# A one-core transformer tower: attention with each image's own keys, the empty slot buffer written in eighteen transfers, and the experts' second product in high and low parts

## The chip, the cores and the metric

The kernel runs on one core of a Trainium2 chip. The metric is device time in microseconds (us) for one execution; lower is better. The kernel before was timed in three runs: 384.33, 384.05 and 383.83 us, median 384.05.

## What is computed

One layer over 64 images of 36 tokens each (2304 tokens, 192 features). Cut to what matters:

```python
h = patchify(x) @ W.T + b                       # embedding, 768 -> 192
a = layernorm(h)
q, k, v = silu(a @ Wq), silu(a @ Wk), silu(a @ Wv)       # 12 heads of 16
decay = where(n >= m, exp(log_slope * (n - m)), 0)       # within an image
out = einsum(einsum(q, k) * decay, v)                    # no softmax
h = h + layernorm((out * sigmoid(a @ Wg1 @ Wg2)) @ Wo, ln_w, ln_b)
z = layernorm(h)
top 2 of 8 experts for each token, 720 slots an expert, slots in token order
# each expert, on its own rows zb (w13: 192 -> 2 x 512, w2: 512 -> 192)
y = zb + (silu(g) * u) @ w2.T,   g, u = rmsnorm(zb) * norm_w @ w13.T
h = h + sum over the two experts of weight * y
```

## The kernel before

Five engines run programs of their own and meet at semaphores. There are four stages.

**Embedding** (0 to 48 us): TensorE multiplies 18 tiles of 128 tokens by the patch weights (`embed`, L1025), VectorE normalizes them (`norm_round`), and TensorE turns them into `xnT`, features on partitions.

**Attention and routing** (48 to 195 us): a loop over 32 blocks (`NBLK`) of two images, 72 tokens each (`BLK`). The order of the work is written out by hand in each engine's program. On TensorE, block n is: `energy(n)` (L1094: keys times queries for both images at once, a 72x72 square a head of which VectorE's mask keeps the two 36x36 squares on the diagonal); the items of `items_of(n)`, that is `values(n+1)` (L1085) and one or two projections for the next four blocks (`proj` L1062, `gates` L1079); the output projection of finished token tiles (`project_out` L1120); and `attention(n)` (L1107). Items go through a ring of two PSUM banks (`ps_ring`) that ScalarE empties, counted by `ring_full` and `ring_taken`. On VectorE, block n is `mask_out(n)` (L796), then routing work of earlier tiles (`out_norm`, `tops`, `counts`, `places`), then `gate_mul(n)` (L802), which `attention(n+1)` waits for.

GpSimd sends the token rows to their slots: `scatter(t)` (L477) is two indirect transfers a tile, placed at blocks 12 to 31 by `SCATTER_AT` and, for the last four tiles, behind the loop. The slot buffer in DRAM must first hold zeros: SyncE writes them as one transfer right after the tiles are loaded (L380), and the padding rows of the output as a second (L383). `load_weights` of the first expert follows on the same queue.

**Eight experts** (195 to 370 us): for each, TensorE runs `hidden` (L1219), `turn_rows` of the next expert (L1207) and `ffn` (L1239). `hidden` has eight steps (two halves of the slots, four blocks of 128 hidden units); a step is nine pairs of products in the type float32r, each operand split in a high and a low part (`w_hi_s`, `w_lo_s`, `z_hi_s`, `z_lo_s`), gate and up side by side in the two halves of the array's rows. A step's sums go to ScalarE (`silus`, L671) and VectorE (`products`, L986), and step s may begin when product s-2 is made (L1226). `ffn` multiplies `act_h` by `w2` in plain float32:

```python
for c in range(HC):
    mm = pe.matmul(ps_y[j % 2][0:SP_, 0:D], act_h[:, c, j * SP_:(j + 1) * SP_],
                   w2_s[u][:, c, :], start=(c == 0), stop=(c == HC - 1))
```

ScalarE weighs the result (`weigh`, L677) and GpSimd adds its rows to the output (`add_rows`, L501). Between its `silus`, ScalarE rounds the next expert's weights (`w_hi_out`, L665) and VectorE makes their low parts (`w_lo_out`, L951); between the two halves of `ffn`, they split the next expert's rows (`z_hi_out` L654, `z_lo_out` L956), with two instructions each, since the last 64 features are also wanted on the other half of the partitions.

## Time and profile before

| | |
|---|---|
| median of three runs | 384.05 us |
| the profiled execution's own time | 383.64 us |
| its span (first to last instruction) | 381.8 us |
| TensorE matmul busy | 351.5 us, 92% |
| TensorE weight load busy | 300.7 us, 79% |
| VectorE busy | 201.6 us, 53% |
| ScalarE busy | 179.5 us, 47% |
| GpSimd busy | 148.0 us, 39% |
| granted TensorE clock, mean | 0.975 of full speed |

The page gives for each engine its busy time, cuts the span in 40 slices with the clock that TensorE was granted and the share of the DMA engines in use, and follows the chain of work that ended last back to the start. A busy matmul engine is not one at its peak: a product's record lasts longer than the time it keeps the next one waiting, so the distance from one record to the next counts, and it is read from the chain or from the starts.

### The profile page before, as it was taken

The numbers are of one execution on the slowest core, as the hardware profiler recorded it, in microseconds if no ns is written. First come the engines' busy times: TensorE is split into PE (matmuls) and PEld (weight loads), VectorE is DVE, ScalarE is ACT, GpSimd is POOL, SyncE is SP. The second block draws the span as 40 slices with busy tenths as digits, with TensorE's granted clock in tenths as the row PEclk, the third lists the DMA queues.
The fourth block names the chain that finished last, engine by engine and source line by source line (L and its number), as shares of the span: only waits on it lengthen the run. The fifth ranks groups of instructions, "written<-read, shape, count | busy, mean of one in ns | idle before, by whom it ended". The sixth has DMA issues, their size and how long they took to land.

```text
span 381.8 us, 9816 instructions
## 1 busy us (share of the span) xinstructions
PE 351.5 (92%) x3486; PEld 300.7 (79%) x3489; DVE 201.6 (53%) x644; ACT 179.5 (47%) x460; POOL 148.0 (39%) x144
## 2 busy tenths in 40 slices
PE   4899999999999999994699999999999999999960
PEld 4799967767766676672259999999999999999950
DVE  0455656265585657678836545463555544453210
ACT  0151062445556656635454655555555646544220
POOL 3001075010174272377700361808163452708441
PEclk9999999999999999998699999999999999999995
DMA  6955796000010110111177473745645464604221
GB/s 208 282 160 174 293 370 153 2 2 2 2 56 33 54 62 16 64 65 55 64 202 216 94 150 86 146 99 86 134 54 136 92 139 91 90 1 46 24 29 19
DMA packets 28915, 38.66 MB, mean 101 GB/s; under 512 B 4339, under 2 KB 19987, under 8 KB 28883
## 3 DMA queue, kind: packets, MB, share of 16 engines
q1 hardware_dynamic: 17695, 28.98, 26.2%
q0 software_dynamic: 8640, 8.06, 13.5%
q10 hardware_dynamic: 2548, 1.19, 1.3%
q8 instruction: 20, 0.33, 0.4%
q14 instruction: 12, 0.10, 0.1%
HBM read 23.00 MB, written 15.22 MB: 100 GB/s over the span
## 4 chain that ended last, share of the span: by engine, by line
PE 87%; DMA 3%; DVE 3%; issue 2%; POOL 1%; ACT 1%; SPq 0%; POOLq 0%; DVEq 0%
PE bank L1234 24%; PE trio L1246 16%; PE bank L1033 9%; PE bank L1066 8%; PE bank L1088 6%; PE trio L1103 5%; PE bank L1114 5%; PE bank L1216 3%; PE bank L1082 3%; DMA hold<-xT 2%; PE bank L1129 2%; PE bank L1130 2%; PE trio L1175 2%; PE trio L1043 1%; DMA slots<-zrow,slot_at 1%
## 5 line engine op out<-in xcount | busy, mean ns | idle before, releaser
L508 POOL DMA_INDIRECT out<-hold,si x48 | 76.0, 1584 | 107.3 <-ACT hold L682 98.1
L1246 PE MATMUL trio<-w_s,hold 128*120 128x192 f32 x384 | 65.2, 326 | 1.1 <-DVE hold L993 1.1
L1234 PE MATMUL bank<-z_hi_s,w_hi_s 64*128 64x360 f32 x192 | 63.0, 328 | 0.5 <-DVE z_lo_s L964 0.3
L1246 PEld LDWEIGHTS trio<-w_s,hold 128*120 128x120 f32 x384 | 61.8, 183 | 1.6 <-DVE hold L993 1.4
L1234 PE MATMUL bank<-z_lo_s,w_hi_s 64*128 64x360 f32 x192 | 62.1, 323 | 0.0
L1234 PE MATMUL bank<-z_hi_s,w_lo_s 64*128 64x360 f32 x192 | 62.0, 323 | 0.0
L675 ACT ACTIVATE hold<-bank 128x360 f32<-128x360 f32 x64 | 30.2, 472 | 54.2 <-PE bank L1234 54.2
L1033 PE MATMUL bank<-wT_s,hold 128*128 128x192 f32 x216 | 39.4, 344 | 6.3 <-DMA hold<-xT 6.3
L1033 PEld LDWEIGHTS bank<-wT_s,hold 128*128 128x128 f32 x216 | 37.8, 202 | 6.8 <-issue 4.9
L481 POOL DMA_INDIRECT slots<-zrow,slot_at x36 | 36.4, 1010 | 10.7 <-issue 9.4
L1234 PEld LDWEIGHTS bank<-z_hi_s,w_hi_s 64*128 64x128 f32 x192 | 35.3, 184 | 3.2 <-issue 2.6
L799 DVE TENSOR_TENSOR ed<-trio,decay 72x864 f32<-72x864 f32 x32 | 33.7, 1052 | 7.6 <-PE trio L1103 7.6
L993 DVE TENSOR_TENSOR hold<-hold,bank 128x360 f32<-128x360 f32 x32 | 16.9, 529 | 36.8 <-ACT hold L675 36.7
L1234 PEld LDWEIGHTS bank<-z_hi_s,w_lo_s 64*128 64x128 f32 x192 | 35.4, 185 | 0.0
L1234 PEld LDWEIGHTS bank<-z_lo_s,w_hi_s 64*128 64x128 f32 x192 | 35.3, 184 | 0.0
L682 ACT ACTIVATE hold<-trio,wslot 120x192 f32<-120x192 f32 x48 | 20.2, 421 | 27.0 <-PE trio L1246 26.7
L1235 PE MATMUL bank<-z_hi_s,w_hi_s 64*128 64x360 f32 x96 | 32.0, 333 | 0.0
L1235 PE MATMUL trio<-z_lo_s,w_hi_s 64*128 64x360 f32 x96 | 31.1, 323 | 0.0
L1235 PE MATMUL bank<-z_lo_s,w_hi_s 64*128 64x360 f32 x96 | 31.0, 323 | 0.0
L1235 PE MATMUL trio<-z_hi_s,w_lo_s 64*128 64x360 f32 x96 | 31.0, 323 | 0.0
L1235 PE MATMUL trio<-z_hi_s,w_hi_s 64*128 64x360 f32 x96 | 31.0, 323 | 0.0
L1235 PE MATMUL bank<-z_hi_s,w_lo_s 64*128 64x360 f32 x96 | 31.0, 323 | 0.0
(152 smaller groups left out, 740.4 us busy)
## 6 DMA issues: line engine op xcount, KB each, us to landing
hold<-xT SPq DMA_DIRECT2D x18, 384.0 KB, 3.2
slots<-zin SPq DMA_DIRECT2D x1, 4728.0 KB, 15.6
zin<-slots SPq DMA_DIRECT2D x16, 277.0 KB, 4.9
w_r<-w13T SPq DMA_DIRECT2D x8, 384.0 KB, 4.6
w_s<-w2T SPq DMA_DIRECT2D x8, 384.0 KB, 4.8
w_r<-w13T SPq DMA_DIRECT2D x8, 256.0 KB, 4.8
out<-h SPq DMA_DIRECT2D x3, 384.0 KB, 2.8
w_r<-w13T SPq DMA_DIRECT2D x8, 128.0 KB, 4.7
```

Source lines behind the costliest of these rows:

```text
L481: pool.indirect_dma_start(out=slots, in_=zrow[:, t, :], in_offset=None, out_offset=bass.IndirectOffsetOnAxis(ap=slot_at[:, t, k:k + 1], ax ...
L508: pool.indirect_dma_start(out=out, in_=yo[u][:, j, :], in_offset=None, out_offset=bass.IndirectOffsetOnAxis(ap=si[u][:, j:j + 1], axis=0), ...
L675: act.activation(silu_g[s % 2], ps_g[s % 2][:, 0:MOV], ACT.Silu).then_inc(silu_ready, 1)
L682: act.activation(yo[u][:, j, :], ps_y[j % 2][0:SP_, 0:D], ACT.Copy, scale=wslot[u][:, j:j + 1]).then_inc(y_ready, 1)
L799: dve.tensor_tensor(ed[:, :, :, :], trio[0:BLK, :, 0:4 * BLK].rearrange("p j (f n) -> p f j n", f=2), decay_v, ALU.mult).then_inc(ed_ready, 1)
L1033: mm = pe.matmul(ps_h[u][:, 0:D], xt[u][:, k, :], wT_s[:, k, :], start=(k == 0), stop=(k == KC - 1))
L1066: mm = pe.matmul(out_[0:M, 0:CHUNK], weights(k), xnT[:, k, c * CHUNK:(c + 1) * CHUNK], start=(k == 0), stop=(k == 1))
L1088: mm = pe.matmul(out_[0:BLK, 0:D], xnT[:, k, n * BLK:(n + 1) * BLK], wv_s[:, k, :], start=(k == 0), stop=(k == 1))
L1103: mm = pe.matmul(trio[0:BLK, j, f * 2 * BLK:(f + 1) * 2 * BLK], kT[c % 2][f][rows_, cols], qm[c % 2][f][rows_, :, cols], start=True, stop= ...
L1234: mm_g = pe.matmul(ps_g[s % 2][:, 0:MOV], w[lower, c, mine], z[lower, c, cols], **ends)
L1235: mm_u = pe.matmul(ps_u[s % 2][:, 0:MOV], w[upper, c, mine], z[upper, c, cols], **ends)
L1246: mm = pe.matmul(ps_y[j % 2][0:SP_, 0:D], act_h[:, c, j * SP_:(j + 1) * SP_], w2_s[u][:, c, :], start=(c == 0), stop=(c == HC - 1))
```

## The change

- **Each image with its own keys.** Every energy and attention product is made once for each image, on half the columns: image 0's keys on partitions 0 to 63, image 1's from 64 on. The decay table, `ed` and the mask have half the elements; the attention sums lie in two banks (`duo`), so `gate_mul` takes two instructions; `values` writes the two images to the two halves of the partitions; `gates` runs over all 112 rows, with zeros above. `ranks` (the slot numbers' running counts) becomes an item of the ring, copied out by ScalarE.
- **The buffer filled in eighteen transfers.** The zeros go out in sixteen pieces and the padding in two, each held back until `ring_taken` has reached its number (2, 3, 5, ... 30); the first expert's weights wait for 36 to 42. `scatter` waits for all sixteen.
- **The experts' second product in parts.** `products` writes to `act_f`; ScalarE rounds it (`a_hi_out`), VectorE takes the rest (`a_lo_out`). `w2` is rounded (`w2_hi_out`) and its rest taken (`w2_lo_out`). `ffn` then makes two float32r products for each c: high part times both parts of `w2` (384 columns), low part times the high part (192 columns). The two halves of the sum are joined by ScalarE (`weigh`) and VectorE (`add_up`). The sums of `ffn` now lie in the banks of `hidden`. The copy of the last 64 features becomes one ScalarE instruction over both parts (`z_move`).

```diff
         def items_of(n):
             values = (("v", n + 1),) if n + 1 < NBLK else ()
+            if n in PLACE_AT:
+                values = (("r", PLACE_AT[n]),) + values
...
+            for i in range(2 * FILLS):
+                sp.wait_ge(ring_taken, 2 + 5 * i // 3)
+                part = slice(i % 2 * P // 2, (i % 2 + 1) * P // 2)
+                sp.dma_start(empty_rows[part, i // 2, :], ...).then_inc(slots_clear, 16)
...
+            def z_move(e, i):
+                act.wait_ge(z_split, 4 * e + i + 1)
+                act.activation(z_x[other, :, 2, cols], z_x[mine, :, i % 2, cols].bitcast(F32), ACT.Copy).then_inc(z_moved, 1)
...
+            def a_hi_out(e, s):
+                act.wait_ge(a_ready, 8 * e + s + 1)
+                act.activation(act_hi[:, m, ...], act_f[s % 2][:, :], ACT.Copy).then_inc(a_hi, 1)
...
             def act_expert(e, u, last=False):
+                for s in range(early):
                     silus(e, s, s + 1)
-                    if not last and 0 < s <= THIRDS:
-                        w_hi_out(e + 1, 1 - u, s - 1)
+                    if s:
+                        a_hi_out(e, s - 1)
+                    if s < 2:
+                        z_move(e, 2 + s)
+                    if not last and s in (1, 3, 5):
+                        w_hi_out(e + 1, 1 - u, s // 2)
+                    if not last and s == 4:
+                        w2_hi_out(e + 1, 1 - u)
...
             def dve_expert(e, u, last=False):
+                for s in range(early):
                     products(e, s, s + 1)
+                    if s:
+                        a_lo_out(e, s - 1)
+                    if not last and s in (2, 4, 6):
+                        w_lo_out(e + 1, 1 - u, s // 2 - 1)
+                    if not last and s == 5:
+                        w2_lo_out(e + 1, 1 - u)
...
             def energy(n):
-                        mm = pe.matmul(trio[0:BLK, j, f * 2 * BLK:(f + 1) * 2 * BLK], kT[c % 2][f][rows_, cols],
-                                       qm[c % 2][f][rows_, :, cols], start=True, stop=True)
+                        for x in range(2):
+                            keys = SEQ if x else 64
+                            mm = pe.matmul(trio[64 * x:64 * x + keys, j, f * 2 * SEQ:(f + 1) * 2 * SEQ],
+                                           kT[c % 2][f][rows_, at:at + keys],
+                                           qm[c % 2][f][rows_, :, at:at + SEQ], start=True, stop=True)
...
             def attention(n):
-                            mm = pe.matmul(ps_o[32 * j:32 * j + 32, f * BLK:(f + 1) * BLK], ...
+                            for x in range(2):
+                                rows_ = slice(64 * x, 64 * x + SEQ)
+                                mm = pe.matmul(duo[32 * j:32 * j + 32, x, f * SEQ:(f + 1) * SEQ], ...
...
             def ffn(e, u, j):
                 if j % (SJ // 2) == 0:
-                    pe.wait_ge(a_ready, 8 * e + HC * (j // (SJ // 2) + 1))
+                    pe.wait_ge(a_split, 8 * e + HC * (j // (SJ // 2) + 1))
...
                 for c in range(HC):
-                    mm = pe.matmul(ps_y[j % 2][0:SP_, 0:D], act_h[:, c, j * SP_:(j + 1) * SP_],
-                                   w2_s[u][:, c, :], start=(c == 0), stop=(c == HC - 1))
+                    pe.matmul(out_, act_hi[:, c, mine], w2_x[u][:, c, :, :].rearrange("p x d -> p (x d)"), start=(c == 0),
+                              stop=False)
+                    mm = pe.matmul(out_[:, 0:D], act_lo[:, c, mine], w2_x[u][:, c, 0, :], start=False, stop=(c == HC - 1))
```

How the change moves instructions, as the two programs' orders show it. On TensorE, one block of attention (the tenth) with a key projection and a gates product, before (`kT`, `qm`: keys and masked queries; `ed`, `vp`: masked energies and values):

```order
L1103 MATMUL trio<-qm,kT 72x144 x6
L1088 MATMUL bank<-wv_s,hold 72x192 x2
L1066 MATMUL bank<-hold,wkg_s 104x288 x2
L1082 MATMUL bank<-g,wg_s 96x288
L1114 MATMUL bank<-ed,vp 32x72 x12
```

and a block of the same kind now, from the last of its six pairs of energy products on:

```order
L1266 MATMUL trio<-qm,kT 64x72
L1266 MATMUL trio<-qm,kT 36x72
L1238 MATMUL bank<-wv_s,hold 64x192 x4
L1212 MATMUL bank<-hold,wkg_s 104x288 x2
L1229 MATMUL bank<-g,wg_s 96x288
L1281 MATMUL duo<-ed,vp 32x36 x24
```

Six energy products of 144 columns became twelve of 72, twelve attention products of 72 columns became twenty-four of 36, two value products became four, and nothing changed places.

On ScalarE, the first `hidden` steps of the first expert, before (L675 `silus`, L669 `w_hi_out`):

```order
L675 ACTIVATE hold<-bank 128x360 x2
L669 ACTIVATE w_hi_s<-w_r,nw 128x512
L675 ACTIVATE hold<-bank 128x360
L669 ACTIVATE w_hi_s<-w_r,nw 128x512
L675 ACTIVATE hold<-bank 128x360
```

and now (L753 `silus`, L730 `z_move`, L747 `a_hi_out`, L736 `w_hi_out`):

```order
L753 ACTIVATE silu_g<-bank 128x360
L730 ACTIVATE z_x<-z_x 64x2x360
L753 ACTIVATE silu_g<-duo 128x360
L747 ACTIVATE act_hi<-act_f 128x360
L730 ACTIVATE z_x<-z_x 64x2x360
L736 ACTIVATE w_hi_s<-w_r,nw 128x512
L753 ACTIVATE silu_g<-bank 128x360
L747 ACTIVATE act_hi<-act_f 128x360
L753 ACTIVATE silu_g<-duo 128x360
L747 ACTIVATE act_hi<-act_f 128x360
L736 ACTIVATE w_hi_s<-w_r,nw 128x512
```

Between the second and the third silu stood one instruction; now there are three.

On VectorE, the same steps from the third product on (L1106 `products`, L1114 `a_lo_out`, L1066 `w_lo_out`), which before held a product and a `w_lo_out` in turn:

```order
L1106 TENSOR_TENSOR act_f<-silu_g,duo 128x360
L1114 TENSOR_TENSOR act_lo<-act_f,act_hi 128x360
L1066 SCALAR_TENSOR_TENSOR w_lo_s<-w_r,nw,w_hi_s 128x512
L1106 TENSOR_TENSOR act_f<-silu_g,trio 128x360
L1114 TENSOR_TENSOR act_lo<-act_f,act_hi 128x360
```

The low part of step s-1 now stands behind product s and ahead of the weights' low part.

## Rows read from the trace of the kernel before

**Rows 1.** The page's chain that ended last, shares by line.

```profile
PE bank L1234 24%; PE trio L1246 16%; PE bank L1033 9%; PE bank L1066 8%; PE bank L1088 6%; PE trio L1103 5%; PE bank L1114 5%; PE bank L1216 3%; PE bank L1082 3%; DMA hold<-xT 2%; PE bank L1129 2%; PE bank L1130 2%; PE trio L1175 2%; PE trio L1043 1%; DMA slots<-zrow,slot_at 1%
```

**Rows 2.** The chain in one block of attention: start, us, what.

```profile
76.20 0.65 PE trio L1103 x12
76.85 0.80 PE bank L1088 x4
77.65 0.97 PE bank L1066 x4
78.62 0.63 PE bank L1114 x24
```

**Rows 3.** Timeline of TensorE, narrow windows: attention products begun by 67.34 and 67.49.

```profile
67.33 0.26 PE L1114 MATMUL bank<-ed,vp 72*32 72x72 f32 x3
67.33 0.39 PE L1114 MATMUL bank<-ed,vp 72*32 72x72 f32 x9
```

**Rows 4.** Timeline of VectorE, the places of the third batch.

```profile
156.80 0.17 DVE L898 TENSOR_SCALAR zrow<-zrow 128x4 f32<-128x4 f32 x1 [2.61 <-ACT zrow L624]
```

**Rows 5.** Timeline of GpSimd, the scatters from tile 8 on.

```profile
158.21 1.05 POOL L481 DMA_INDIRECT slots<-zrow,slot_at  x1 [0.18 <-issue]
...
174.04 1.04 POOL L474 TENSOR_TENSOR rs<-ve,mhalf 128x4 f32<-128x4 f32 x1 [0.56 <-DVE ve L839]
...
179.36 1.05 POOL L481 DMA_INDIRECT slots<-zrow,slot_at  x1 [0.98 <-DVE zrow L898]
...
189.66 0.97 POOL L481 DMA_INDIRECT slots<-zrow,slot_at  x1 [0.30 <-issue]
```

**Rows 6.** Groups of instructions: shapes, count, busy us, mean ns, idle before.

```profile
L799 DVE TENSOR_TENSOR ed<-trio,decay 72x864 f32<-72x864 f32 x32 | 33.7, 1052 | 7.6 <-PE trio L1103 7.6
L993 DVE TENSOR_TENSOR hold<-hold,bank 128x360 f32<-128x360 f32 x32 | 16.9, 529 | 36.8 <-ACT hold L675 36.7
L953 DVE SCALAR_TENSOR_TENSOR w_lo_s<-w_r,nw,w_hi_s 128x512 fp32r<-128x512 f32 x24 | 17.7, 746 | 0.0
L682 ACT ACTIVATE hold<-trio,wslot 120x192 f32<-120x192 f32 x48 | 20.2, 421 | 27.0 <-PE trio L1246 26.7
L669 ACT ACTIVATE w_hi_s<-w_r,nw 128x512 fp32r<-128x512 f32 x24 | 16.9, 714 | 0.0
L1139 PEld LDWEIGHTS bank<-gw_b,ones 96*128 96x128 f32 x4 | 0.5, 192 | 0.0
```

**Rows 7.** The chain over one expert, from one turn to the next.

```profile
232.90 0.77 PE bank L1216 x6
233.67 3.90 PE trio L1246 x24
...
238.19 3.90 PE trio L1246 x24
...
254.14 0.77 PE bank L1216 x6
```

**Rows 8.** Timeline of weight loads with 9-column products behind them.

```profile
60.72 0.53 PEld L1139 LDWEIGHTS bank<-gw_b,ones 96*128 96x128 f32 x4
```

**Rows 9.** Timeline of ScalarE in one expert.

```profile
233.40 0.47 ACT L661 ACTIVATE z_hi_s<-bank 128x360 fp32r<-128x360 f32 x1
233.88 0.46 ACT L663 ACTIVATE z_hi_s<-bank 64x360 fp32r<-64x360 f32 x1
...
245.26 0.47 ACT L675 ACTIVATE hold<-bank 128x360 f32<-128x360 f32 x1 [0.93 <-PE bank L1234]
245.63 0.72 ACT L669 ACTIVATE w_hi_s<-w_r,nw 128x512 fp32r<-128x512 f32 x1
246.75 0.47 ACT L675 ACTIVATE hold<-bank 128x360 f32<-128x360 f32 x1 [0.40 <-PE bank L1234]
```

**Rows 10.** Timeline of TensorE, the last three blocks of `ffn`.

```profile
365.66 4.16 PE L1246 MATMUL trio<-w_s,hold 128*120 128x192 f32 x24 [1.12 <-DVE hold L993]
```

**Rows 11.** The page's DMA issues: size each, median us to landing.

```profile
slots<-zin SPq DMA_DIRECT2D x1, 4728.0 KB, 15.6
```

More of the change, by code:

```diff
@@ L32 @@
 NBLK = NTOK // BLK
+KEYS = 64 + SEQ
 CB = 4
@@ L78 @@
 _at = 0
-for _name, _n in (("ident", P), ("mask", 2), ("tri", P), ("diff", BLK), ("keep", BLK), ("iota", E), ("ids", NT),
+for _name, _n in (("ident", P), ("mask", 2), ("tri", P), ("diff", SEQ), ("keep", SEQ), ("iota", E), ("ids", NT),
                   ("trash", 2 * NT), ("slot_id", SJ), ("reset4", 5 * E), ("reset2", 3 * E)):
@@ L324, in half_of, with y_bank @@
             return (e - u) // 2
+        def y_bank(e, j):
+            return ps_y_last[j] if isinstance(e, int) and e == E - 1 else ps_y[j]
         def z_bank(e, i):
@@ L681, in weigh @@
                 act.wait_ge(ffn_done, SJ * e + j + 1)
[L682 to L683 removed]
+                act.activation(yo[u][:, j, :], y_bank(e, j)[0:SP_, 0:D], ACT.Copy,
+                               scale=wslot[u][:, j:j + 1]).then_inc(y_begun, 1)
             def act_expert(e, u, last=False):
[L686 removed]
+                early = HC + 1 if last else 2 * HC
+                for s in range(early):
                     silus(e, s, s + 1)
[L688 to L696 removed]
+                    if s:
[6 more added lines that the diff above has]
+                        w2_hi_out(e + 1, 1 - u)
+                if last:
+                    a_hi_out(e, early - 1)
+                    for j in range(SJ // 2):
+                        weigh(e, u, j)
+                    for s in range(early, 2 * HC):
+                        silus(e, s, s + 1)
+                        a_hi_out(e, s)
+                    for j in range(SJ // 2, SJ):
+                        weigh(e, u, j)
+                else:
+                    z_hi_out(e + 1, 0)
+                    z_hi_out(e + 1, 1)
+                    a_hi_out(e, 2 * HC - 1)
+                    weigh(e, u, 0)
+                    z_move(e + 1, 0)
+                    z_move(e + 1, 1)
+                    weigh(e, u, 1)
+                    weigh(e, u, 2)
+                    z_hi_out(e + 1, 2)
+                    z_hi_out(e + 1, 3)
+                    for j in range(SJ // 2, SJ):
                         weigh(e, u, j)
@@ L705, in _ @@
                 base(t)
-            for i in range(4):
-                z_hi_out(0, i)
+            z_hi_out(0, 0)
+            z_hi_out(0, 1)
+            z_move(0, 0)
+            z_move(0, 1)
+            z_hi_out(0, 2)
+            z_hi_out(0, 3)
+            w2_hi_out(0, 0)
             act_expert(0, 0)
@@ L996, in dve_expert @@
             def dve_expert(e, u, last=False):
-                for s in range(2 * HC):
+                early = HC + 1 if last else 2 * HC
+                for s in range(early):
                     products(e, s, s + 1)
-                    if not last and 1 < s <= THIRDS + 1:
-                        w_lo_out(e + 1, 1 - u, s - 2)
-                if not last:
+                    if s:
[4 more added lines that the diff above has]
+                        w2_lo_out(e + 1, 1 - u)
@@ L1002, in dve_expert @@
+                if last:
+                    a_lo_out(e, early - 1)
+                    for j in range(SJ // 2):
+                        add_up(e, u, j)
+                    for s in range(early, 2 * HC):
+                        products(e, s, s + 1)
+                        a_lo_out(e, s)
+                    for j in range(SJ // 2, SJ):
+                        add_up(e, u, j)
+                else:
                     z_lo_out(e + 1, 0)
+                    a_lo_out(e, 2 * HC - 1)
+                    for j in range(SJ // 2):
+                        add_up(e, u, j)
@@ L1003, in dve_expert @@
                     z_lo_out(e + 1, 1)
+                    for j in range(SJ // 2, SJ):
+                        add_up(e, u, j)
                     slot_values(e + 1, 1 - u)
```

289 lines of the change are left out of this document (177 added, 112 removed).

## The prediction

> **What bounds the kernel now.** I read the chain of work that ended last first, since 92% busy says little of a pipelined engine. It is TensorE nearly throughout: the experts' first products 24% of the span on L1234 alone, their second product (L1246) 16%, the attention loop's items below them [rows 1]. The chain inside one attention block shows why: energy, values, projection and attention follow each other with nothing between [rows 2]. So in both large stages what counts is the distance from one product to the next, and each edit there is priced by it. Two places are not TensorE's. From 158.2 us on GpSimd sends scatters almost back to back until 189.7 [rows 5], and the rows of the first expert can only be loaded behind the last of them; and the tail, where TensorE waits 1.12 us for VectorE [rows 10]. Last I read what else runs beside `hidden`, because the change fills ScalarE there: a silu each 1.49 us, with one weight rounding between two of them [rows 9].
>
> Everything below is a difference to the profiled execution, 383.64 us; the median, 384.05, lies 0.4 above, and I add that at the end. No change means within 0.2% (0.8 us), about what a measurement of this kernel can tell.
>
> **Attention.** An attention block's 24 float32 records start in threes: three had begun by 67.34, nine by 67.49 [rows 3]. So three tiles of the array run side by side, a record is issued each 7 ns or faster, and a round of three takes 0.0625 us, which for 72 columns is two clock cycles of 2.4 GHz each. Eight rounds are 0.50 of the 0.63 us [rows 2]; 0.13 is the change of tiling. Now there are six tiles and half the columns: a round is the larger of 0.031 and six issues, 0.039. Eight rounds: 0.31, a gain of 0.19. Bounds: a gain of 0.25 if issue costs nothing, a loss of 0.63 if 48 records go at today's mean distance (0.63/24 = 0.026). I take the first kind, since the distance within a trio was measured. Energy: four rounds of 144 columns are 0.49 of its 0.65 us; now four of 72, 0.25: gain 0.24, at worst 0 if the two images' tiles follow each other. Values keep four rounds, two tiles wide, but a full-array projection now follows them in another tiling, in the half of the blocks that had one change less: 0.03 a block lost. Together **0.40 us a block**.
>
> The Trainium skill's page TensorE: Matmul & The Clock Gate (Back-to-back issue gap) lets products start no closer than about 25 ns, however few columns they have. By that rule 48 records would take 1.2 us, and attention would get slower. This trace has three starts within 14 ns [rows 3], one on each tile, so it does not agree from tile to tile; what it would do here is rival 2.
>
> How many blocks count? Scatter 8 follows block 25's `places`, so 25 blocks: 10.0 us. The mask halves (864 to 432 elements at 1.04 ns: 1.05 to 0.60 [rows 6]); it lies beside other products except in the first block, 0.45. In the three place blocks of that stretch VectorE waits 2.61 us for ScalarE [rows 4], whose work there doesn't shrink; `gate_mul`, now two instructions, and the next mask hang behind it, and with a block 0.4 shorter `attention` comes to wait about 0.2 each: -0.6. From scatter 8 on the queue of GpSimd holds, 31 us, and the remaining blocks gain only its waits, 0.56 and 0.98 [rows 5], with a little of shorter ones: 2.0. Attention and routing: **-11.9 us** (10.0 + 0.45 - 0.6 + 2.0).
>
> **The fill** (15.6 us in one piece [rows 11]) runs beside the first attention items, where the chain has no transfer: 0. Its cover is gone if the last piece is late: it leaves at the 27th item taken, about block 8, four blocks of 3 us ahead of the first scatter; a piece is a sixteenth, 1 us. SyncE's queue then holds the weights until item 36 to 42, block 14, and their reader comes behind block 31. Nothing else waits on that queue before block 17.
>
> **Start of the experts.** One rounding of 0.47 less for each of the first two parts and half of VectorE's, against two `z_move`: `hidden` starts some 0.6 earlier, and the wider `w2_lo_out` ahead of product 0 takes a part back: **-0.4**.
>
> **Second product.** Now 12 float32 products take 3.90 us, 0.325 each [rows 7]: four cycles a column. The float32r pairs of `hidden` take (254.14 - 238.19 - 3.90)/72 = 0.167 for 360 columns, one cycle and a little. So 384 columns: 0.165 (0.160 to 0.178). The 192-column product would be 0.083, but its weights come first: loads of 128 columns follow each other in (0.53 - 0.192)/3 = 0.112 [rows 6, 8], so 120 need 0.105, and a load starts when the product before it does. Pair 0.270 (0.243 to 0.288), 12 pairs 3.24, gain 0.66 a half. Fifteen halves count: **-9.9 us**.
>
> The sixteenth is the tail: there GpSimd's three row additions follow the first block, and that block now waits, behind the last product, for `a_hi_out` and `a_lo_out` too (0.47 + 0.53), then `add_up` (0.41: L953's 0.746 less 320 elements [rows 6]); its own four pairs give 0.2 back: **+1.1**.
>
> **ScalarE inside `hidden`.** Its copies: rounding 0.48 to the next [rows 9]; `z_move`, 720 elements, 0.80, and `w2_hi_out`, 768, 0.84, both by 0.92 ns an element between 192 and 512 [rows 6]. Behind a silu the next instruction starts after 0.37 [rows 9], behind a weight rounding after 0.61. Step 1 holds silu, `a_hi_out`, `z_move`, `w_hi_out`: 0.37 + 0.48 + 0.80 + 0.61 = 2.26 against 1.49. Silu 2 comes 0.77 late. A product (silu 0.47, VectorE 0.53, handing on 0.1) is wanted 1.49 after its step ends, and its sums arrive 0.16 after that end: slack 0.2. So step 4 waits 0.6. Then VectorE: product 2, the low part of step 1 (0.53) and a weights' low part (0.75) end after silu 3, and product 3 adds 0.2. The later steps (1.46 to 1.69 on ScalarE, then two short ones) fit in what was lost. **+0.8 an expert, seven: +5.6**; from 3 (overlaps hide half) to 12 (another stall at steps 5 and 6). Between the halves of `ffn` ScalarE has some 6 us of work in 7.7: nothing.
>
> Sum: -11.9 - 0.4 - 9.9 + 1.1 + 5.6 = -15.5: 368.1, and 368.5 on the median.
>
> **Rivals.**
> 1. *Small float32r products run at the float32 rate.* No row has one under 360 columns. If 192 columns take 0.325 like today's, a pair is 0.49, a half 5.88: 16 x 1.98 = 31.7 lost instead of 9.9 won. 384.05 - 12.3 + 31.7 + 1.1 + 5.6 = 410. It decides from 0.16 on, where a pair is no faster than today's product. For it: nothing but the gap in the rows; against: `hidden` shows one rate. 7%.
> 2. *Issue bounds attention.* 48 records at 0.026: 0.63 more, energy 0.65 as now: +0.66 x 25 = 16.5, less 0.45; with -3.6 from the experts and their start: 396.5. From 13 ns a record on attention gains nothing. 5%.
> 3. *The two images' tiles follow each other.* Energy and attention as before: 10.8 of the gain lost, and 1 of the scatters' waits: 380. The profile has tiles side by side along columns and along rows, never both. 10%.
> 4. *ScalarE or VectorE holds the experts deeper*, 12 instead of 5.6: 375. For it: ScalarE's sum, 16.6 us (8 silus at 0.37, 8 roundings and 4 `z_hi_out` at 0.48, 4 `z_move` at 0.80, 3 at 0.61, 0.84, 6 `weigh` at 0.33) of an expert of 20.7. 8%.
> 5. *No stall, load hidden*: 5.6 and 15 x 12 x 0.027 = 4.9 more: 358. 8%.
>
> **How the numbers follow.** The forecast, 368.5, has 62%, with 363.5 to 373.5 of its own: pairs +3.2/-4.9, stalls +-2.6, attention +-2.5. Reaching to cases 4, 3 and the near side of 5 gives 361.5 to 381.5; left out are rivals 1 and 2 (12%) and the far side of 5. Faster by over 0.2%: 0.85; slower: rivals 1 and 2 and what like them I didn't see, 0.13; same: 0.02.
>
> **What would show it.** Chain: attention near 0.44 and energy near 0.41 a block; scatters still 31 us from the eighth tile's to the last, starting near 148. `ffn` halves near 3.24, experts 20.7 apart (21.24 now). A wait of TensorE for product 2 or 3 in each expert, near 0.6 and 0.2; silu 2 some 0.8 late. Last `ffn` 2.1 behind its product. I am wrong if the rounds of energy stay at 0.12, if halves stand above 3.9, or if experts are under 20 apart.

## The result and the profile after

The kernel after the change takes 379.92 us (median of 4 runs, 379.22 to 380.31), beside 383.94 for the kernel before in the same comparison: ratio 0.9889, with a 95% interval of 0.9877 to 0.9901. It is faster, by 4.0 us in these medians and not by the 15.5 that were forecast. The profiled execution spans 378.5 us (before 381.8), a difference of 3.3, and the accounts below are made against that.

TensorE is still most of the chain, 78% of the span (87% before).

The chain inside attention blocks of the kernel after (start, us, what; L1238 values, L1212 projection, L1229 gates, L1281 attention, L1266 energy, L1296 output), to be laid beside [rows 2]:

```profile
76.30 0.80 PE bank L1238 x8
77.10 1.15 PE bank L1212 x4
78.25 0.56 PE duo L1281 x41
78.81 0.42 PE trio L1266 x21
...
81.18 0.49 PE bank L1229 x2
...
86.85 0.55 PE bank L1296 x2
...
87.76 0.35 PE bank L1296 x2
...
88.47 0.97 PE bank L1212 x4
```

A block without gates fell from 3.05 to 2.93 only. Energy is 0.42 as forecast (0.41). Attention is 0.56, not the 0.44 of the forecast. And the projection grew from 0.97 to 1.15 where it follows the values; where an output product stands between (at 86.85) that one has the extra 0.20, 0.55 against 0.35 for its like at 87.76, and the projection is back at 0.97. A gates' product is 0.49, where before it was:

```profile
81.67 0.65 PE bank L1082 x2
```

The first block gained nothing. The second block's energy begins at 63.92, and at 63.65 before. The mask there did fall from 1.05 to 0.61, but VectorE's set-up instructions stand behind it, and products of TensorE wait for the last of them. Their pieces of the chain, before (L1137) and now (L1304):

```profile
60.39 0.51 PE bank L1137 x4
60.45 0.51 PE bank L1304 x4
```

GpSimd's scatters in the kernel after (timeline), against [rows 5]. That of tile 8 (the eighth tile's in the forecast) comes 3.5 earlier, the last 4.6:

```profile
154.71 1.05 POOL L538 DMA_INDIRECT slots<-zrow,slot_at  x1 [0.18 <-issue]
...
185.06 0.97 POOL L538 DMA_INDIRECT slots<-zrow,slot_at  x1 [0.30 <-issue]
```

The experts: pieces of the chain from one turn (L1370) to the next, and the silu 2 of the same expert in ScalarE's timeline, against [rows 7, 9]:

```profile
228.65 0.77 PE bank L1370 x6
...
232.78 0.62 PE bank L1370 x6
...
236.74 0.36 PE bank L1391
...
240.80 0.69 ACT z_x L730
241.65 0.71 ACT w_hi_s L736
242.35 0.37 ACT silu_g L753
242.74 0.54 DVE act_f L1106
243.33 0.43 PE bank L1391
...
249.56 0.77 PE bank L1370 x6
```

```profile
242.26 0.45 ACT L753 ACTIVATE silu_g<-bank 128x360 f32<-128x360 f32 x1
```

A half of the second product is 232.78 - 228.65 - 0.77 = 3.36 us, so a pair 0.28, against 3.90. `hidden` grew: 249.56 - 236.74 = 12.82, against 254.14 - 238.19 - 3.90 = 12.05 [rows 7]. The chain leaves TensorE there once an expert, for ScalarE's step 1: copy, weight rounding, silu 2, product 2, and only then step 4 of TensorE. Silu 2 starts 2.35 behind silu 1 (at 239.91), 0.86 more than the 1.49 of before. Experts stand 20.91 apart; before it was 21.24.

The whole, by stretches of the two profiles (the forecast by the terms of the prediction):

| stretch | before | after | forecast | found |
|---|---|---|---|---|
| to the last scatter | 189.66 | 185.06 | -11.9 | -4.6 |
| from it to the first product of `hidden` | 9.52 | 9.72 | -0.4 | +0.2 |
| to the next expert's turn | 12.42 | 12.90 | +0.8 | +0.5 |
| six experts | 127.41 | 125.50 | -3.1 | -1.9 |
| from the last turn to the end | 42.8 | 45.3 | -0.9 | +2.5 |
| sum | 381.8 | 378.5 | -15.5 | -3.3 |

So most of what is missing, 7.3 us, is in attention and routing; 3.4 are behind the last turn and 1.2 in the six experts. Some single runs of changed kernels took longer at a lower granted clock: the medians below count them, the ratios do not.

### The profile page after: what moved, and what is told of

It reads as the page before. It is cut to its first block, busy times and chain, and to the rows that moved or that the text cites. A ratio compares the mean times of both kernels' runs of the same rounds, so it can differ in the third digit from the quotient of the medians.

```text
span 378.5 us, 12756 instructions
## 1 busy us (share of the span) xinstructions
PE 342.8 (91%) x4769; PEld 289.4 (76%) x4769; DVE 222.2 (59%) x764; ACT 216.0 (57%) x536; POOL 148.7 (39%) x148
## 3 DMA queue, kind: packets, MB, share of 16 engines
q10 hardware_dynamic: 2574, 1.15, 1.3%
## 4 chain that ended last, share of the span: by engine, by line
PE 78%; ACT 5%; issue 4%; DMA 4%; DVE 3%; POOL 2%; ACTq 0%; SPq 0%; POOLq 0%; DVEq 0%
PE bank L1391 10%; PE bank L1212 9%; PE duo L1391 9%; PE bank L1238 7%; PE duo L1179 6%; PE duo L1281 5%; PE trio L1411 5%; PE trio L1266 4%; PE bank L1179 3%; PE duo L1411 3%; PE bank L1370 3%; DMA hold<-xT 2%; PE bank L1296 2%; PE trio L1413 2%; PE bank L1411 2%
## 5 line engine op out<-in xcount | busy, mean ns | idle before, releaser
L1391 PE MATMUL bank<-z_x,w_hi_s 64*128 64x360 f32 x192 | 48.7, 333 | 3.2 <-DVE act_f L1106 3.2
L1392 PE MATMUL duo<-z_x,w_hi_s 64*128 64x360 f32 x192 | 48.8, 334 | 0.0
L1391 PE MATMUL duo<-z_x,w_hi_s 64*128 64x360 f32 x192 | 47.2, 325 | 0.0
L1392 PE MATMUL trio<-z_x,w_hi_s 64*128 64x360 f32 x192 | 47.1, 325 | 0.0
L1391 PEld LDWEIGHTS bank<-z_x,w_hi_s 64*128 64x128 f32 x192 | 32.2, 184 | 7.6 <-DVE act_f L1106 4.3
L1114 DVE TENSOR_TENSOR act_lo<-act_f,act_hi 128x360 fp32r<-128x360 f32 x64 | 33.8, 528 | 1.8 <-ACT act_hi L747 1.7
L1391 PEld LDWEIGHTS duo<-z_x,w_hi_s 64*128 64x128 f32 x192 | 33.0, 184 | 0.8 <-issue 0.2
L747 ACT ACTIVATE act_hi<-act_f 128x360 fp32r<-128x360 f32 x64 | 32.0, 499 | 2.2 <-DVE act_f L1106 2.2
L1392 PEld LDWEIGHTS trio<-z_x,w_hi_s 64*128 64x128 f32 x192 | 33.0, 184 | 0.0
L1392 PEld LDWEIGHTS duo<-z_x,w_hi_s 64*128 64x128 f32 x192 | 32.2, 184 | 0.0
L1391 PE MATMUL duo<-z_x,w_lo_s 64*128 64x360 f32 x96 | 31.0, 323 | 0.0
L1392 PE MATMUL trio<-z_x,w_lo_s 64*128 64x360 f32 x96 | 31.0, 323 | 0.0
L1392 PE MATMUL duo<-z_x,w_lo_s 64*128 64x360 f32 x96 | 31.0, 323 | 0.0
L1238 PE MATMUL bank<-wv_s,hold 96*64 96x192 f32 x256 | 27.9, 339 | 0.0
L1106 DVE TENSOR_TENSOR act_f<-silu_g,duo 128x360 f32<-128x360 f32 x32 | 16.9, 528 | 18.2 <-ACT silu_g L753 18.2
L1281 PEld LDWEIGHTS duo<-ed,vp 36*32 36x32 f32 x1536 | 16.8, 107 | 13.0 <-issue 11.6
L730 ACT ACTIVATE z_x<-z_x 64x720 fp32r<-64x720 f32 x32 | 25.7, 804 | 1.0 <-DVE z_x L1073 0.2
```

Source lines behind the costliest of these rows:

```text
L730: act.activation(z_x[other, :, 2, cols], z_x[mine, :, i % 2, cols].bitcast(F32), ACT.Copy).then_inc(z_moved, 1)
L747: act.activation(act_hi[:, m, sh * MOV:(sh + 1) * MOV], act_f[s % 2][:, :], ACT.Copy).then_inc(a_hi, 1)
L1114: dve.tensor_tensor(act_lo[:, m, cols], act_f[s % 2][:, :], act_hi[:, m, cols].bitcast(F32), ALU.subtract).then_inc(a_split, 1)
L1238: mm = pe.matmul(out_[64 * x:64 * x + 64, 0:D], hold1[0:HALF, at:at + 64], wv_s[:, k, :], start=(k == 0), stop=(k == 1))
L1281: mm = pe.matmul(duo[32 * j:32 * j + 32, x, f * SEQ:(f + 1) * SEQ], vp[n % 2][rows_, PAIRS * f + j, 2 * HD * odd:2 * HD * (odd + 1)], ed[r ...
L1391: mm_g = pe.matmul(ps_g[s % 2][:, 0:MOV], w[lower, c, mine], z[lower, c, cols], **ends)
```

## The experiments

Medians, with the ratio to the kernel before in the same comparison (95% interval) where there is one. The kernel after stands at 0.9889 [0.9877, 0.9901].

| kernel | us | ratio |
|---|---|---|
| `gates_before` | 381.74 | 0.9940 [0.9922, 0.9959] |
| `values_wide` | 376.58 | 0.9788 [0.9766, 0.9811] |
| `z_move_later` | 379.92 | 0.9865 [0.9834, 0.9896] |
| `w_later` | 375.24 | 0.9764 [0.9737, 0.9792] |
| `tail` | 379.87 | 0.9842 [0.9800, 0.9884] |
| `tail_warm` | 378.52 | 0.9858 [0.9834, 0.9881] |
| `best` | 374.52 | 0.9745 [0.9723, 0.9766] |
| `fill_one` | 400.37 (four runs, 389.55 to 413.33) | |
| `loads_free` | 390.28 (two runs) | 1.0143 [1.0118, 1.0168] |
| `loads_free_again` | 380.30 | 0.9899 [0.9868, 0.9931] |
| `fill_one_held` | 379.60 (two runs) | 0.9874 [0.9848, 0.9900] |
| `after_again` | 379.82 | 0.9879 [0.9840, 0.9919] |
| `attention_half` | 373.60 (one run) | |
| `attention_twice` | 423.64 (one run) | |
| `no_low_act` | 361.59 (one run) | |
| `fill_one_half` | 401.60 (one run) | |

### Values in one product

```diff
-                    for x in range(2):
-                        at = n * BLK + x * SEQ + k * NTOK
-                        mm = pe.matmul(out_[64 * x:64 * x + 64, 0:D], hold1[0:HALF, at:at + 64], wv_s[:, k, :],
+                    at = min(n * BLK + k * NTOK, 2 * NTOK + 64 - SEQ - P)
+                    mm = pe.matmul(out_[:, 0:D], hold1[0:HALF, at:at + P], wv_s[:, k, :], start=(k == 0),
```

> The kernel after, with values made by one product of 128 columns of weights for each half of the contraction in place of two of 64 side by side. The second image of a block then takes the values of wrong tokens (and in the last block the first one too); nothing else is left out. Theory A (the tiling changes between values and what follows, and that costs 0.18 to 0.20 a block): values stay at 0.80, the projection behind them falls from 1.15 to 0.97, the first output product behind them from 0.55 to 0.35, all else stands; 25 blocks lie before the eighth tile's scatter, so that scatter comes 4.5 to 5.0 earlier (154.7 to 150) and the whole takes 375.2. Rival B (the projection waits there for its bank or for an eviction): it stays at 1.15 and the whole at 379.9.

Its chain (here L1237 values, L1212 projection, L1295 output):

```profile
84.64 0.85 PE bank L1237 x4
85.48 0.35 PE bank L1295 x2
...
88.85 0.85 PE bank L1237 x4
89.70 0.97 PE bank L1212 x4
```

The projection is back at 0.97 and the output product at 0.35; values themselves take 0.05 more. Tile 8's scatter came at 150.89 instead of 154.71, 3.8 earlier and not the 4.5 to 5.0 expected, and the whole is 3.3 us faster than the kernel after, not 4.7. In the chain theory A holds: what was lost behind the values goes when they are no longer written through two tiles of 64 columns.

### Gates on zero rows, in the kernel before

```diff
-                pe.matmul(out_[0:HALF, 0:CHUNK], wg2_s[HALF:HALF + G, f * HALF:(f + 1) * HALF],
-                          g1[c % 2][HALF:HALF + G, :], start=True, stop=True).then_inc(ring_full, 1)
+                pe.wait_ge(pads_zero, 3)
+                pe.matmul(out_[0:HALF, 0:CHUNK], wg2_s[:, f * HALF:(f + 1) * HALF], g1[c % 2][:, :], start=True,
+                          stop=True).then_inc(ring_full, 1)
```

> The kernel before, with only the gates' product widened from 16 to 112 rows of contraction by zero rows. Theory A (a product on 16 rows at row 96 is another tiling, and each change of tiling costs about 0.16): the gates' product falls from 0.65 to 0.49 in the chain, 13 of them lie before the eighth tile's scatter, so 2.1 less: 382.0 against 384.05. Rival B (the 0.65 is the product's own time, or what is saved is waited for elsewhere): 0.65 stays, or a wait takes its place, and the time is 384.0.

```profile
80.89 0.49 PE bank L1087 x2
```

The chain has 0.49 where it had 0.65, and the kernel is 2.4 us faster than before. Rival B is out. That the 0.16 are a change of tiling, and not a slower product on 16 rows, this run alone does not tell; `values_wide`, with 0.18 at another such change, speaks for it. This line of the change, to which the prediction gave no term, is by itself worth more than half of what the whole change brought.

### The records of attention

```diff
-                    for odd in range(2):
+                    for odd in range(1):
```

> The kernel after, with the odd heads left out of the attention product: 24 records a block instead of 48. Theory A (the first 32 records start 6.7 ns apart and only those behind them at 8.3 ns or more after a pause of 0.04 to 0.08, since what stands ready ahead of the array is no more): 24 records take 0.13 to 0.16 and 24 x 0.0067, 0.29 to 0.30. Rival B (each record costs the same, 0.43/48 = 0.0090): 0.345. Rival C (one image's tiles follow the other's): 0.13 + 0.25 = 0.38.

```profile
75.90 0.28 PE duo L1281 x21
```

0.28: theory A. The first 24 records start 6.7 ns apart, 0.16 us, with 0.12 for the change of tiling ahead of them. The other 24 of the kernel after add 0.28 with no change of tiling among them, 11.7 ns each. The timeline of the kernel after shows where: the window 81.60 to 81.80 holds 32 of the 48 records. The other 16 begin from 81.84 to 82.03, 0.19 us for 15 distances, so 12 to 13 ns each.

```profile
81.60 0.40 PE L1281 MATMUL duo<-ed,vp 36*32 36x36 f32 x32
...
81.60 0.63 PE L1281 MATMUL duo<-ed,vp 36*32 36x36 f32 x48
```

The other way round, all 48 twice:

```diff
-                for f in range(2):
+                for f in (0, 1, 0, 1):
```

> The kernel after, with all 48 records of a block's attention issued a second time into the same places (same result, 96 records a block). It measures what a further record costs once the first 32 are gone. Theory A (beyond them records come in pairs 16.6 ns apart, 8.3 ns each): 0.56 + 48 x 0.0083, so 0.96 a block. Rival B (only one pause of some 0.1 behind the 32nd, the array's own pace of 6.7 ns after it): 0.88. Rival C (the pause comes again behind each further 32): 1.05.

```profile
94.16 0.96 PE duo L1281 x68
```

0.96 (0.98 in the block before), so the 48 further records add 0.40 to 0.42, 8.3 to 8.8 ns each, as theory A has it, and the pause behind the 32nd does not come again with each 32. The 12 to 13 ns of the last 16 above are more than theory A's 8.3. What sets either pace is not shown. (The whole, 423.64 in its single run, says little: the granted clock was 0.50 from 70 to 86 us and again in later stretches.)

### ScalarE inside `hidden`

```diff
-                    if s < 2:
-                        z_move(e, 2 + s)
+                    if s in (0, 2):
+                        z_move(e, 2 + s // 2)
```

> The kernel after, with ScalarE's second copy of the turned rows moved from step 1 to step 2 of the experts' first products. Theory A (ScalarE's step 1, 2.26 us for a step of 1.47, makes silu 2 late and TensorE waits 0.58 for product 2): that wait goes, silu 3 comes 0.2 late and is hidden by the slack, experts stand 20.3 apart and not 20.9; seven of them, 375.7. Rival B (VectorE, which has as much to do, or the stall only moves on to step 3, where a weight rounding follows): experts 20.6 to 20.9 apart, 378 to 379.9.

```profile
222.10 0.43 PE L1391 MATMUL bank<-z_x,w_hi_s 64*128 64x360 f32 x1 [0.38 <-ACT z_x L730]
```

No gain, and by neither theory's road. Step 4 of TensorE waits for this very copy, which now ended at 221.97 (ScalarE's step 2 runs beside TensorE's step 3): the wait for product 2 had become a wait for `z_x`. I had read the buffer's due time one step too late. The weight rounding has no such date:

```diff
-                    if not last and s in (1, 3, 5):
-                        w_hi_out(e + 1, 1 - u, s // 2)
+                    if not last and s in (2, 3, 5):
+                        w_hi_out(e + 1, 1 - u, (2, 3, 5).index(s))
...
-                    if not last and s in (2, 4, 6):
-                        w_lo_out(e + 1, 1 - u, s // 2 - 1)
+                    if not last and s in (3, 4, 6):
+                        w_lo_out(e + 1, 1 - u, (3, 4, 6).index(s))
```

> The kernel after, with ScalarE's first weight rounding moved from step 1 to step 2 (the third to its place at 5, the second at 3 as now) and VectorE's first low part of the weights from step 2 to 3; the copies of the turned rows stay at steps 0 and 1, since step 4 of TensorE waits for both. Theory A (ScalarE's step 1 alone makes the stall; now it is 1.65, 0.18 over a step of 1.47, which the slack of 0.2 hides): TensorE's wait of 0.58 for product 2 goes and nothing takes its place, experts stand 20.3 apart and not 20.9, the whole takes 375.7. Rival B (VectorE, with 1.57 a step from step 3 on and 1.77 at step 5, holds it at product 5 or 6 instead): experts 20.6 to 20.9 apart, 378 to 379.9.

TensorE's timeline, two turns of this kernel:

```profile
225.78 0.42 PE L1370 MATMUL bank<-cst,zin 120*128 120x120 f32 x2
...
246.04 0.42 PE L1370 MATMUL bank<-cst,zin 120*128 120x120 f32 x2
```

20.26 apart and not 20.91, with no wait of TensorE between. Theory A: the stall came from step 1. The edit moved VectorE's low part too, but the chain of the kernel after leads from the wait over product 2 and silu 2 to ScalarE's weight rounding and copy.

### The pair of the second product

```diff
-                    pe.matmul(out_, act_hi[:, c, mine], w2_x[u][:, c, :, :].rearrange("p x d -> p (x d)"), start=(c == 0),
-                              stop=False)
-                    mm = pe.matmul(out_[:, 0:D], act_lo[:, c, mine], w2_x[u][:, c, 0, :], start=False, stop=(c == HC - 1))
+                    mm = pe.matmul(out_, act_hi[:, c, mine], w2_x[u][:, c, :, :].rearrange("p x d -> p (x d)"), start=(c == 0),
+                                   stop=(c == HC - 1))
```

> The kernel after, with the product of the low part of the activations left out of the experts' second product (that part of the computation is missing). Theory A (a pair of 0.278 is 0.165 for 384 columns and 0.105 for the load behind the narrow product): 12 products of 0.165 to 0.17, 2.0 a half. Rival B (the wide product itself takes 0.195 as the distances of starts read): 2.35 a half. Experts' distance is not read from this run alone, as ScalarE then has less time between the halves.

```profile
208.45 0.70 PE bank L1411 x4
209.16 1.40 PE duo L1411 x8
...
211.17 2.17 PE trio L1411 x12
```

2.10 and 2.17 for twelve products: 0.175 to 0.18 for 384 columns. That is nearer to theory A (2.0) than to B (2.35); the narrow product then costs 0.10, what was forecast for the load behind it. The pair was undersized by the wide product's 0.010 to 0.015, less what the narrow one took less.

### The last expert

Before its first half TensorE of the kernel after stands still for 1.55 us, before its second for 2.37 (timelines of TensorE and VectorE):

```profile
350.57 0.41 PE L1411 MATMUL trio<-w_x,act_hi 128*120 128x384 f32 x1 [1.55 <-issue]
...
361.13 0.43 PE L1411 MATMUL bank<-w_x,act_hi 128*120 128x384 f32 x1 [2.37 <-DVE act_lo L1114]
```

```profile
349.50 0.53 DVE L1106 TENSOR_TENSOR act_f<-silu_g,duo 128x360 f32<-128x360 f32 x1 [0.57 <-ACT silu_g L753]
349.95 1.19 DVE L1114 TENSOR_TENSOR act_lo<-act_f,act_hi 128x360 fp32r<-128x360 f32 x2
```

The first half needs the low parts of steps 0 to 3, and that of step 3 stands in VectorE's queue behind product 4, which comes only after TensorE's own step 4. The edit takes it ahead of the product (and ScalarE's high part ahead of the silu) there:

```diff
                 for s in range(early):
+                    if last and s:
+                        a_lo_out(e, s - 1)
                     products(e, s, s + 1)
-                    if s:
+                    if not last and s:
                         a_lo_out(e, s - 1)
...
                     for s in range(early, 2 * HC):
                         products(e, s, s + 1)
-                        a_lo_out(e, s)
+                        if s > early:
+                            a_lo_out(e, s - 1)
+                    a_lo_out(e, 2 * HC - 1)
```

> The kernel after, with the order of ScalarE and VectorE changed in the last expert alone: the high and low part of a step are made before the silu and product of the next one in its first five steps, and the low part of a step after the product of the next in its last three. Theory A (in the last expert the first half of the second product waits 1.55 us because the low part of step 3 stands behind product 4, and the last three steps alternate at 1.55 instead of 1.47): the 1.55 goes, 0.3 more at the end, and the last half still finds the clock at 0.5: 378.1. Rival B (what is saved before the first half is waited for by the second, since both hang on the last silu): 379.5.

```profile
349.69 0.41 PE L1417 MATMUL trio<-w_x,act_hi 128*120 128x384 f32 x1 [0.85 <-issue]
```

The wait fell from 1.55 to 0.85, and the one before the second half from 2.37 to 2.16. That is less than thought, and the times show no gain (0.9842 [0.9800, 0.9884], beside 0.9889): they don't decide between the theories. `tail_warm` adds to it:

```diff
                         hidden(e, u, HC + 1, 2 * HC)
+                        pe.wait_ge(y_ready, SJ * e + 3)
+                        stay_warm(ps_z[0], 10)
```

> As the kernel tail, and ten products on ones into a free bank fill TensorE's wait ahead of the last half. Theory A (the 2.4 us without a product let the clock fall to half, and eight of the last twelve pairs took 0.52 instead of 0.28): the granted clock stays at 1.00 there, all twelve pairs take 0.28, the first of the three last blocks ends 1.0 sooner (four pairs) and the row additions follow it; 377.1. If the additions hang on the last block instead, 1.9: 376.2. Rival B (the clock falls all the same, or GpSimd's row additions, 1.9 us apart, set the end whatever TensorE does): 378.1.

Windows of TensorE, first of the kernel after and then of `tail_warm` (window, busy, count, granted clock, DMA share, GB/s):

```profile
359.00:361.00 2.00, 0.00 (x0) 1.00 0.46 45
361.00:363.00 2.00, 1.86 (x9) 0.64 0.01 1
363.00:365.00 2.00, 2.00 (x10) 0.51 0.00 0
```

```profile
359.00:361.00 2.00, 2.00 (x13) 1.00 0.12 15
361.00:363.00 2.00, 2.00 (x16) 1.00 0.00 0
```

After 2.37 us without a product the clock fell from 2.4 to 1.2 GHz under the last half; with the gap filled it stayed at 2.4. The time is 1.4 lower than the kernel after, half of the 2.8 that I had thought of, and the two intervals touch. What the filled gap alone brings isn't told from `tail` and `tail_warm`, whose intervals overlap. So the clock's part is shown in the windows, a gain in time is not.

### The fill and the loads behind it

```diff
-            for i in range(2 * FILLS):
-                sp.wait_ge(ring_taken, 2 + 5 * i // 3)
...
+            sp.dma_start(empty_rows, zin[0][:, :, :].rearrange("p j d -> p (j d)").unsqueeze(1)
+                         .broadcast_to([P, FILLS, SJ * ROW])).then_inc(slots_clear, 16)
...
-                    sp.wait_ge(ring_taken, 36 + 2 * i)
```

> The kernel after, with the buffer filled in one piece and the pads in one piece as before, and the first weights' loads not held to the items taken. Theory A (the fill is hidden in either form): 379.9, within 0.8. Rival B (the single 15.6 us piece holds up the loads that run beside it, or its spacing is what gave part of the gain): first attention block later than 57.0 and 381 to 384.

Neither: 400.37, and none of its four runs is below 389.55. Its chain, and TensorE's windows (of the run of 400.78):

```profile
62.79 2.34 issue
65.14 0.27 PE duo L1275 x7
```

```profile
56.00:60.00 4.00, 3.85 (x115) 1.00 0.98 224
60.00:62.00 2.00, 2.00 (x16) 1.00 1.02 202
62.00:64.00 2.00, 0.79 (x43) 1.00 0.53 111
...
66.00:68.00 2.00, 2.00 (x16) 0.52 0.04 8
68.00:72.00 4.00, 4.00 (x56) 0.50 0.00 0
```

TensorE stops for 2.34 us in the middle of one attention product, with nothing to wait for that a semaphore would show; then the clock is at 1.2 GHz for some 45 us, which is worth about 20 us. The DMA engines were full until 62. The packets of the instruction queue point to what was missing: in the kernel after, the window 60.0 to 60.6 holds its first packet in this part; in `fill_one` there is none until the window 62 to 64.

```profile
q8 instruction: 1, 0.02, 3.5%
```

Three kernels test it: one with less code, and each part of the edit alone.

> The kernel fill_one with the odd heads left out of the attention product (24 records a block, 48 instructions less). Theory A (the 2.34 us pause inside the first attention product is TensorE running out of instructions, whose next 16 KB were behind the fill): the pause no longer lies in the first attention product but 24 pairs of load and product later, in the energy of block 1 or behind it, and ends at the same time, near 65.1, so it is 1 to 1.7 long. Rival B (the pause is a wait of the attention product for its data or its bank): it lies in the attention product as before, 2.3 long.

```profile
66.94 1.59 PE L1206 MATMUL bank<-hold,wkg_s 96*104 96x288 f32 x4 [1.12 <-issue]
```

The pause left the attention product and lies ahead of a projection: 24 + 24 + 8 + 8 = 64 records behind the start of attention 1. In `fill_one` it lay behind 41 of them (48 less the 7 that follow the pause), and attention 0, ahead of them, has lost 24: 41 + 24 = 65. So the pause sits at a count of instructions and not at a piece of work, which rival B doesn't give. It ended later than I had said, at 66.94, but so did the packet come later: at 64.3 to 64.4, and at 62.6 to 62.7 in `fill_one`, each time 2.4 to 2.6 us ahead of the pause's end. The number of these packets goes with TensorE's records: 20 before, 24 with half the attention, 30 after, 42 with twice the attention. And `attention_twice`, with the fill in pieces, has pauses of TensorE without a releaser too, ten from 0.26 to 1.20 us between 63 and 189.

> The kernel after, with the fill and the pads in one piece each, but the first weights' loads held to the 36th to 42nd item taken as there. Theory A (the fill in one piece keeps all DMA engines full to 62 us, and TensorE's next 16 KB of instructions come late): a pause of about 2 us in the first attention blocks, then a clock of 0.5 for tens of us, 395 to 410, as with fill_one. Rival B (it was the weights' loads behind the fill that kept the engines full): no pause, 379.9.

379.60: no pause, so theory A is out. One piece of 4.7 MB costs nothing as long as the weights' loads are not behind it. TensorE's windows there:

```profile
56.00:60.00 4.00, 4.00 (x112) 1.00 0.39 112
```

The kernel before has the same order as `fill_one`, the fill in one piece and the loads not held, and its DMA engines are as full:

```profile
60.00:62.00 2.00, 1.88 (x22) 1.00 1.03 227
```

It has no such pause, and its clock stays at 1.00. Its first instruction packet in this part comes only in the window 65.0 to 65.5, when the engines are free. In the kernel after, with its many small products, that packet comes some 5 us earlier (60.0 to 60.5). So the order of the transfers that did no harm before does harm with this program.

> The kernel after, fill and pads in eighteen pieces as there, but the first expert's weights (1.15 MB) are loaded as soon as SyncE's queue comes to them, not at the 36th to 42nd item taken. Theory A (of fill_one's 20 us lost, the single piece of 4.7 MB made all, since it kept all 16 DMA engines at 100% until 62 us and TensorE's next instructions came late behind it): 379.9, no pause, clock 1.00 through the attention. Rival B (the loads of weights do the same as the fill): a pause of one to two us inside a block near item 30 and a clock of 0.5 behind it, 385 to 400.

It took 390.28 (two runs), without a pause but with the clock at 0.50 from 60 to 80 us. So it was run again, beside the kernel after:

> The kernel loads_free once more (weights' loads not held, all else as after). Theory A (the early loads have no hand in its clock of 0.5 from 59 to 82 us, since TensorE's gaps before it are those of the kernel after, 0.12, 0.44 and 0.15): some of its runs take 379.9 and some 390. Rival B (the loads bring the fall): all take 389 to 391.

> The kernel after once more, beside loads_free_again on the same chip. Theory A (the fall of the clock in the first blocks comes at random): one or two of its runs may take 390 too. Rival B (holding the loads back prevents it): all take 379 to 380.5.

380.30 and 379.82, in four runs each: the loads alone, with the fill in pieces, need cost nothing. Of the changed kernels here only `fill_one` and `fill_one_half`, with the fill in one piece and the loads right behind it, have the DMA engines full from 56 to 62.

Why the clock fell in the two earlier runs of `loads_free` is open: TensorE's gaps before it were those of the kernel after. Single runs of four other kernels fell too: `values_wide` 381.84, `z_move_later` 393.41, `w_later` 395.90, `tail` 423.28, with granted clocks of 0.955 to 0.859 over the whole. The 34 runs of the kernel before lie between 383.41 and 385.34. So a clock that falls without the pause is a rival for the 20 us of `fill_one`. For the pause as their cause speak all five runs of `fill_one` and `fill_one_half`, none under 389.55, and that in both traces the clock is at half within 2 us of the pause's end. It is argued, not shown; shown is the pause, and that it goes with late instructions.

### The two edits together

> The kernels w_later and tail_warm in one: the first weight rounding at step 2 in every expert, the last expert's parts reordered, and ten products that keep TensorE busy ahead of the last half. Theory A (the parts lie in different stages and add up): 375.2 less the 1.4 to 2.5 of tail_warm, 372.7 to 373.8. Rival B (the tail's gain was the noise of its medians): 375.2.

374.52 against 384.77: ratio 0.9745, the fastest here, 1.4% ahead of the kernel after, and between the two theories (372.7 to 373.8, and 375.2). From `w_later` (0.9764) it isn't told apart; that the tail adds anything on top is not shown. Its last half ran at full clock too.

## Why the forecast missed

**Attention, -11.9 against -4.6.** Here the prediction failed most, in three terms. First, "I take the first kind": six issues at the 6.5 to 7 ns of [rows 3] for every record. The rate is right for the first 32 and wrong beyond, where the last 16 take 0.19 us behind a pause of 0.04: 0.56 and not 0.44. [Rows 3] could not show this, as a block of before has 24. Second, "0.03 a block lost" for the values' tiles: 0.18 are lost in each block (`values_wide`). In the other direction the gates' zero rows gain 0.16 in each block that has them, which the prediction had no term for (`gates_before`). Third, the first block was to give 0.40 and another 0.45 by its mask; it starts the second one 0.27 later, since TensorE waits there for VectorE's set-up behind the mask and not for the mask.

By block: 0.07 + 0.23 - 0.18 = 0.12 in place of 0.40, and 0.28 with gates; over the 24 blocks from the second energy to the 26th, with 12 gates, 4.8. The profiles have 91.90 and 88.01, so 3.9: of the missing 0.9, 0.4 went behind the first place block, where the energy waits (waits of place blocks were priced at 0.6), and about 0.1 each in four blocks that have gates and output products both. The 31 us of scatters shrank by 1.1, not 2.0.

The Trainium skill's page TensorEngine Tiling (Array Packing), Key Properties, says that a change of tiling mode drains TensorE. The trace agrees, as far as 0.16 to 0.20 us went or came with each such change here. The Trainium skill's page Advanced Engine Details and Errata, Engine Queue Depths, gives TensorE a queue of 64 entries. The trace agrees in this way: 32 records with their 32 weight loads are 64, and that is where the pace changed. It is a match of numbers, counted in records, of which each attention product has two; no run tests it.

**Fill, 0.** Right for the pieces as for one (`fill_one_held`), but I named no cover for the loads that follow, nor what else travels by DMA. Either form of the fill is free while the loads are held back, which I took for a mere order in a queue. The Trainium skill's page Advanced Engine Details and Errata, ISA Cache, gives 16 KB as the size of a line of instructions. The trace agrees: the page of the kernel after lists 30 packets, 0.49 MB, on the instruction queue, 16 KB each.

**Start of the experts, -0.4.** The part that was priced came: from the second turn to the first product of `hidden` 2.49, and 2.88 before. But the second turn stands 7.23 behind the last scatter and not 6.64, as it waits for its rows: +0.2 in all. Why the rows come later is open.

**Second product, -9.9.** The mechanism was right; the pair is 0.28 where 0.27 was forecast, so 0.55 a half and not 0.66: -8.3 over fifteen halves. The mis-sized part is the wide product, 0.175 to 0.18 where 0.165 was taken.

**ScalarE in `hidden`, +0.8 an expert.** `hidden` grew by 0.77, at the place and by the road foretold: silu 2 late by 0.86 (forecast 0.77), TensorE waiting 0.58 at step 4 (0.6). At step 5 it lost under 0.1, where 0.2 was forecast. `w_later` takes the stall away.

**Tail, +1.1.** Mis-sized. Between the last turn and the end +2.5 were found where -0.9 was forecast. The terms: 1.55 ahead of the first half, from VectorE's order, which I didn't follow through the last expert (forecast nothing); 1.25 more ahead of the second (2.37, before 1.12; forecast 1.0); and 1.2 from that half's first product to the end (17.4, before 16.1), most of it since the clock had fallen: its first four pairs took 2.1 us in place of 1.1. The three halves gave back 1.6.

**Rivals.** None of the five. Attention did not lose by issue (rival 2: 0.56 is less than 0.63), though the pace of its last 16 records took most of the 0.19 that were forecast for it. The images' tiles did run side by side, so rival 3's 380 is the right number for a wrong reason. That 379.92 lies within the range of 361.5 to 381.5 is luck in the same way: the range reached so far to take in rivals 3 and 4, and neither happened.

## What to carry to other kernels

Count the changes of tiling in a loop before and after an edit, in both directions: each was worth 0.16 to 0.20 us here, nearly as much as halving the columns of a block's energy products (0.23). A rate measured on a short burst of small products holds for bursts as short: 6.7 ns for 32 records here, 8 to 13 beyond. Where code is unrolled into many small instructions, TensorE has to be fed instructions by DMA as well: keep the DMA engines from being full when the next ones are due, and look in the trace for a pause without a releaser. An order of transfers that did no harm before a change, as here, can do harm after it.

## What the runs showed that I had not expected

- A change of TensorE's tiling: 0.16 (gates, 0.65 to 0.49), 0.18 (projection, 0.97 to 1.15), 0.20 (output product, 0.35 to 0.55).
- Records of small float32 products on six tiles start 6.7 ns apart for the first 32; the next 16 take 0.19 us (12 to 13 ns each), and 48 more 0.40 to 0.42 us.
- Instructions arriving behind a full DMA: 2.34 us of pause. A clock of 1.2 GHz followed, for about 45 us although TensorE was busy throughout.
- A gap of 2.37 us ahead of the last half is followed by half the clock for some 3.5 us; with ten dummy products in the gap the clock stays full.
